# Embedding gathers on GpSimd: the wait for one more unit's products at each gather is taken out

### Which function is being tuned?

```python
e = jnp.stack([tbl_0[ids[:, 0]], tbl_1[ids[:, 1]],
...
    tbl_31[ids[:, 31]]], axis=1)             # (512, 32, 64)
p = e[:, ids_x, :]                            # all pairs x < y: (512, 496, 64)
q = e[:, ids_y, :]
pw = jnp.einsum('bpi,pij->bpj', p, w)         # w: (496, 64, 64)
z = jnp.einsum('bpj,bpj->bp', pw, q)
h = jnp.concatenate([z, dense_ctx], axis=1)   # (512, 512)
h = jnp.maximum(h @ W_top1 + b_top1, 0.0)     # 512 -> 512
h = jnp.maximum(h @ W_top2 + b_top2, 0.0)     # 512 -> 256
y = h @ W_top3                                # 256 -> 1
```

### What does the change do?

In the loop over GpSimd's gathers, the wait for unit `(c - 1) * NU + x` is removed: gather x of chunk c, for c of 1 and more, no longer waits until that unit's products are in PSUM. The wait for room in `emb` at the first gather of chunks 2 and 3 stays, and so do the row sums that GpSimd makes between gathers (`("pool", x)` in `ROWS`: after gather 25 of chunk 2 and gather 31 of chunk 3) and after the last gather.

```diff
@@ -280,9 +280,6 @@
             pool.wait_ge(s_idx, 16)
             for c in range(BCH):
                 for x in range(FIELDS):
-                    if c:
-
-                        pool.wait_ge(u_ready, (c - 1) * NU + x + 1)
                     if c >= EC and x == 0:
 
                         pool.wait_ge(mult_done, (c - EC + 1) * NU)
```

### What did one profiled run look like?

The page is one execution under the profiler, slowest core; times in us unless marked ns, Lnnn a source line. Parts: engine busy times, 40 slices in busy tenths (PEclk is TensorE's granted clock), DMA queues, the critical chain, the costliest instruction groups (busy, mean ns, idle before and its releaser), DMA issues.

```text
span 276.4 us, 7291 instructions
## 1 busy us (share of the span) xinstructions
PE 213.3 (77%) x2584; PEld 148.1 (54%) x2584; DVE 174.4 (63%) x159; ACT 156.0 (56%) x1182; POOL 150.6 (54%) x186
## 2 busy tenths in 40 slices
PE   0134000997987988799979949899889999999995
PEld 0032000464636566477567627467568657776884
DVE  0000100887783786887878764588879699988851
ACT  1100000678696747588865682668678659998401
POOL 4777772565462664555627752465636475276600
PEclk9998555699997999999999977999999999999999
DMA  6577687411010110101101110111101000000000
GB/s 182 178 226 242 213 260 245 164 24 24 14 28 10 21 27 14 26 14 27 21 10 23 22 19 10 21 23 19 26 18 19 18 6 2 6 0 0 5 2 4
DMA packets 9895, 15.30 MB, mean 55 GB/s; under 512 B 3073, under 2 KB 3329, under 8 KB 9730
## 3 DMA queue, kind: packets, MB, share of 16 engines
q1 hardware_dynamic: 5762, 10.63, 11.6%
q0 software_dynamic: 4096, 4.20, 7.6%
HBM read 14.82 MB, written 0.00 MB: 54 GB/s over the span
## 4 chain that ended last, share of the span: by engine, by line
PE 72%; another core or an unknown queue 11%; issue 8%; POOL 2%; DVE 2%; ACT 2%; DMA 1%; DVEq 0%
PE pu L487 22%; PE pu L495 21%; PE pz L512 15%; PE pt L519 5%; PE pt L462 4%; PE pt L531 3%; POOL emb L289 2%; DVE turned L396 1%; DVE prod L414 1%; PE pu L519 1%; DMA emb<-in_tbl,idx 1%; PE pt L541 1%; ACT turned L317 1%; DMA idx<-in_ids 1%
## 5 line engine op out<-in xcount | busy, mean ns | idle before, releaser
L289 POOL DMA_INDIRECT emb<-in_tbl,idx x128 | 121.1, 946 | 95.2 <-PE pu L487 35.1
L317 ACT ACTIVATE turned<-turned 128x64 f32<-128x64 f32 x560 | 134.3, 245 | 2.9 <-issue 1.5
L317 ACT ACTIVATION_READ_ACCUMULATOR turned<-turned 128x1 f32 x560 | 107.1, 191 | 1.4 <-issue 1.4
L396 DVE TENSOR_TENSOR turned<-pu,emb 128x1024 f32<-128x1024 f32 x64 | 76.5, 1218 | 25.3 <-PE pu L487 23.7
L414 DVE TENSOR_TENSOR prod<-pu,eT 128x1024 f32<-128x1024 f32 x48 | 57.8, 1219 | 46.9 <-remote 35.0
L495 PEld LDWEIGHTS pu<-eT,ws 64*128 64x128 f32 x1024 | 63.9, 192 | 15.1 <-issue 14.0
L495 PE MATMUL pu<-eT,ws 64*128 64x128 f32 x1024 | 69.3, 282 | 2.6 <-ACT eT L308 1.0
L487 PE MATMUL pu<-ws,eT 64*128 64x512 f32 x256 | 68.9, 635 | 1.8 <-DVE turned L396 0.9
L308 ACT COPY eT<-pt 128x128 f32<-128x128 f32 (+2 forms) x32 | 11.8, 369 | 79.2 <-remote 37.5
L512 PE MATMUL pz<-prod,select 128*32 128x128 f32 x1024 | 44.4, 289 | 13.9 <-issue 13.5
L462 PE MATMUL pt<-identity,emb 128*128 128x128 f32 x64 | 15.0, 316 | 41.7 <-ACT eT L308 25.1
(11 more groups left out here) (24 smaller groups left out, 30.7 us busy)
## 6 DMA issues: line engine op xcount, KB each, us to landing
ws<-in_w SPq DMA_DIRECT2D x32, 256.0 KB, 3.5
emb<-in_tbl,idx POOLq DMA_INDIRECT x128, 2.4
w1s<-in_w SPq DMA_DIRECT2D x1, 1024.0 KB
zT<-in_dense SPq DMA_DIRECT2D x1, 512.0 KB
w2s<-in_w SPq DMA_DIRECT2D x1, 512.0 KB
idx<-in_ids SPq DMA_DIRECT2D x1, 64.0 KB, 1.9
identity<-in_ident SPq DMA_DIRECT2D x1, 64.0 KB, 1.9
w3s<-in_w SPq DMA_DIRECT2D x1, 1.0 KB
```

Source lines behind the costliest of these rows:

```text
L289: nc.gpsimd.indirect_dma_start(out=emb[:, c % EC, x, :], out_offset=None, in_=tables[x], in_offset=bass.IndirectOffsetOnAxis(ap=idx[:, c, ...
L317: i = nc.scalar.activation(t, t, ACT.Copy, accum_out=zB[:, b // NT % 2, b % NT * 16 + v:b % NT * 16 + v + 1])
L396: nc.vector.tensor_tensor(turned[:, b % RB, :, :].rearrange("p (x f) i -> p x (f i)", x=2), u.rearrange("p x s i -> p x (s i)"), e, ALU.mu ...
```

### How fast was the old version?

| what | value |
|---|---|
| time, median of 3 runs | 277.44 us (277.1 to 279.88) |
| profiled execution: its own time / its span | 278.24 us / 276.4 us |
| mean granted TensorE clock | 0.932 |
| busy: TensorE / VectorE / ScalarE / GpSimd | 77% / 63% / 56% / 54% |
| gathers on GpSimd (L289) | 128, 121.1 us busy, 946 ns each |
| chain that ended last | TensorE 72%, another core or an unknown queue 11%, issue 8%, GpSimd 2% |

### What was predicted before the run?

The prediction took TensorE to set the end after 49 us, with later gathers already landing in time and the long hole staying. Its terms summed to 0, half a microsecond either way, giving 277.4 us, range 275.4 to 279.9 us.

### Did it help?

New time over old: 1.319, so slower.

The kernel after takes 366.9 us (median of 10 runs, 365.18 to 370.33), the kernel before 277.92 us (median of 10 runs). The ratio is 1.319, 95% interval 1.314 to 1.324. The prediction was 277.4 us, range 275.4 to 279.9 us, with 0.14 for slower.

What follows compares the result with a forecast made beforehand.

Steps and rivals of the forecast that it cites:

- Later gathers land in time, so nothing hangs on them: TensorE alone waited for gathers, four times, 16.3 us, last ending at 18.43 us on chunk 0; nothing later to win.
- The prediction's sum: Effects over the whole kernel sum to 0, half a microsecond either way from moved instruction loads and clock dips.
- The hole until 48.75 us is instructions behind the weights: ScalarE's copy at 48.75 us, after 29.57 us of waiting, read as instructions loaded behind the weights; the hole stays.
- A pace 1.3 times as high adds 3 points of DMA time: Later in the kernel, gathers fill a tenth of the DMA time; the faster pace adds 3 points.
- The slower case: In GpSimd's hole, four gathers in 4.94 us delay ScalarE's and VectorE's loads up to 1.25 us each; 282 us, chance 0.14.

### Why was the prediction wrong?

**The main cause.** GpSimd's gathers, issued one behind the other every 1.25 us, hold up the instructions of TensorE, VectorE and ScalarE, and the waits that the change removed were what broke the gathers into short runs. Without them TensorE stood outside its work for 148.8 us of the span after 63.1 us, in three holes that lie on three bursts of 64, 26 and 32 gathers. With a 0.46 us addition behind each gather, and none of the removed waits, the kernel takes 257.65 us instead of 366.9 us. The distance between gathers is the cause, not whether they run ahead of TensorE: in the kernel before with only chunk 0's gathers spaced, all waits are in place, yet 21 of chunk 1's gathers came 1.25 us apart (their units had been finished in advance) and TensorE was busy 8.6 of 29 us beside them.

**"Later gathers land in time, so nothing hangs on them": right, and beside the point.** The kernel after shows the same four waits of TensorE for a gather, 16.2 us after 16.3. The prediction's sum looked only for engines that wait for the gathers' data. The harm came to engines that wait for nothing of the gathers at all: a matmul with no wait went out once every 2.8 us in the third hole.

**"The hole until 48.75 us is instructions behind the weights": the step that failed.** The prediction saw a copy of ScalarE that waited 29.57 us and a GpSimd that had issued 33 gathers without a break, and blamed the weights. This is why it put the change at nothing. No instruction was loaded in that hole: the trace's first packet on a queue that carries instructions came after 55 us, when the engines had been back at work since 48.7 us. And with chunk 0's gathers 1.60 us apart ScalarE copies and TensorE multiplies from 22 us on, with the weights still loading (at a slower pace, as the gathers' landing paces them). The hole was the phenomenon itself, 26 us of it, already paid for in the kernel before. Read so, it would have given the order of the price: the change lengthens the first burst by 39 us and makes two more, of 26 and 32 gathers, 32 and 40 us long.

**"A pace 1.3 times as high adds 3 points of DMA time": a true number for the wrong resource.** DMA was busy 12% in the second and third hole. The limit isn't the DMA engines' time, nor the bytes: with a quarter of the bytes per row in chunks 1 to 3 the kernel took 368.19 us, against 366.9 us.

**The slower case was seen, and its price was four gathers.** The prediction's way to a slower time came near the mechanism: gathers hold up the other engines, by four gathers of 1.25 us, which gives 282 us. It took what is held up for instruction loads, which the traces don't show, and sized it as a delay by the gathers' own length, once. In fact the hold lasts as long as gathers keep coming and then 2 to 5 us more, and 90 of the 96 later gathers stood in the three bursts: the term measured 89 us and not 5. A chance of 0.14 was low, given that the change brings to all chunks the pace beside which a hole stood in the profile.

**Where the 89 us lie.** The first hole ends 39 us later (87.62 after 48.75 us). From 143.9 to 169.5 us TensorE was busy 2.25 of 25.6 us, from 223 to 267 us 10.49 of 44 us. That is 39 + 23.4 + 33.5 = 96 us, and 7.1 us of longer matmuls come on top (the granted clock was 0.50 to 0.55 over the holes, for the most part the lower level of 1.2 GHz). The span grew by 92.8 us, so some 10 us are won back; TensorE ran without a break behind the holes, 20.00 of the 20 us from 100 to 120 us for one.

**How few gathers it takes.** With the waits put back at every eighth gather only, so that groups of eight stand between idle stretches of 9 to 17 us, the kernel took 346.03 us, 66 us more than the kernel before beside it; 10 us of that is one run of forty at the start, the rest about 5 us a group. In one such group TensorE stopped with the fourth gather. The kernel before itself stutters within a run of six (gaps of 1.02 us near 160 us).

**What is not settled.** No run shows which resource the gathers take from the sequencers. The Trainium skill ("SBUF — State Buffer", section "Who interferes with whom") says that DMA never contends with a compute engine and that "PE and ACT never wait on anyone". That speaks of ports of SBUF; here TensorE's issue gaps of 2.43 us and ScalarE's of 1.20 us fall in a stretch of gathers, so the contention lies elsewhere, and for planning the measurement decides. It isn't a wait for instructions to be loaded: none was loaded while the engines came back from the holes, and single instructions dribble out on two engines at the same time. Whether the count of rows or the count of gathers matters was not tried.

### What carries over to other kernels?

Before taking a wait from a queue of GpSimd gathers, look at what it does to their spacing: a wait that no data needs may be the only break between them. If other engines show "issue" or "remote" gaps while GpSimd gathers in a row, put a short GpSimd operation behind each gather; 0.35 us more distance was enough here and made this kernel 7% faster than the one before, though GpSimd's 1.60 us a gather then set much of its time. An unexplained hole in the kernel before is the first thing to price, as a change may make more of it.

### What did the runs show of the hardware that was not expected?

- Indirect DMAs of 128 rows, issued by GpSimd 1.25 us apart, hold up single instructions of TensorE, ScalarE and VectorE, from the fourth or fifth gather on in a group of eight and a run of six, and for 2.4 us (a run of 8) to 5 us (runs of 33 and more) behind the last. In chunk 0, where TensorE had little to do, it still took up matmuls at 22.87 us, with sixteen gathers issued. At 1.60 us apart no such hole opened in 128 gathers; the longest issue gap between TensorE's sums was 0.4 us.
- The hold needs a real break: once 33 unbroken gathers had gone, gathers 1.60 us apart kept it up for another 29 us. An estimate from this: if a backlog worth 4.75 us is worked off in 18 steps, a gather is served in about 1.60 - 4.75 / 18 = 1.34 us, a little more than the 1.25 us at which GpSimd issues. That is a rough picture and no more: by it 33 gathers would leave 3 us and eight 0.7 us, where 4.75 and 2.4 us were seen.
- The bytes of a row (256 or 64) make no difference (366.9 and 368.19 us).
- In none of the four holes of the kernels before and after did an engine wait for a load of its instructions: the queues that carry them moved nothing from 7 us and more before the engines resumed to 7 us and more behind that.
- The added 128x128 addition costs 0.46 us, but only 0.35 us of distance, as the gap around a gather shrinks from 0.30 to 0.16 us and the addition goes between.
